# Metaformer block with routed experts: 256 rows of the first expert's w1 and w3 pass moved among the routing steps in float32

### What does this kernel compute?

```python
def reference(x, w3, w7, w15, w_mix, gate_w, w1, w2, w3e):   # x: (4, 512, 16, 32)
    x = x + conv(_ln_c(x), w3, w7, w15, w_mix)   # causal depthwise convs of 3, 7, 15 taps, mixed 96 -> 32
    t = to_tokens(x)                             # 2048 tokens of 512
    n = _ln_t(t)
    probs = softmax(n @ gate_w.T)                # 8 experts
    top_w, top_i = top_k(probs, 2)               # normalised to sum 1
    full_w = scatter(top_w, top_i)
    h = silu(n @ w1[e]) * (n @ w3e[e])           # every expert e: 512 -> 1024
    y = h @ w2[e]                                # 1024 -> 512
    return from_tokens(t + sum_e(y[e] * full_w[:, e]))
```

### What was edited?

Batch zero's slot table is multiplied in conv step 24 and from it GpSimd gathers the first two tiles (256 rows) of expert zero, from tokens of batch zero alone; `carry[1]` is raised to at least 256 so that batch one starts behind them. TensorE multiplies these rows with w1 and w3 in plain float32 (64 matmul calls of 256 columns), in pieces among the logits, counts and slots of batch one. `up(0)` then has 288 columns in place of 512: the two other tiles and the 32 rows of the tail, whose own products for expert zero go; `down_end` multiplies them by w2. Half of the token rows of each batch are made by ScalarE (Abs, then Relu) and half by VectorE. Two units of weights have raw buffers of their own and are loaded ahead of the last conv step.

```diff
+FRONT = 2
+DVE_ROWS = 8
+BACK = (GROUP - FRONT) * P + TAIL
 def unit_work(e):
     if e == 0:
-        return {4: (0, 4), 5: (0, 5), 6: (1, 0), 7: (1, 1)}
+        return {0: (0, 2), 1: (0, 3), 3: (0, 4), 5: (0, 5), 6: (1, 0), 7: (1, 1)}
...
             for t in range(NS * LONG, STEPS + 2):
+                if t == STEPS - 1:
+                    sp.wait_ge(step_ps, STEPS - 1)
+                    load_unit(0, 0)
+                    load_unit(0, 1)
+                if t == STEPS:
+                    sp.wait_ge(step_ps, STEPS)
+                    sp.wait_ge(wc_lo_out, STEPS)
+                    load_unit(0, 2)
+                    load_unit(0, 3)
...
+            for n in range(XB):
+                pool.wait_ge(xn_st[n], 16 * BATCHES[0][1] // XB)
+            pool.wait_ge(front_src_made, 1)
+            for r in range(FRONT):
+                gather(front_xg[r], front_src[:, r:r + 1], front_in[r], P * BATCHES[0][1])
             for n in range(XB):
                 pool.wait_ge(xn_st[n], 16 * NT // XB)
             pool.wait_ge(src_ready, 1)
-            for r in range(GROUP):
+            for r in range(FRONT, GROUP):
                 gather_rows(0, r)
...
+            def token_rows(g, first, stop):
+
+                act.wait_ge(ranked, g + 1)
+                act.wait_ge(minus_made, 1)
...
+                for a in range(first, stop):
+                    ins = act.activation(row_token[g][:, a, :], iota[:], ACT.Abs, bias=rank_f[g][:, 1, a:a + 1], scale=-1.0)
...
+                for a in range(first, stop, 2):
+                    t = BATCHES[g][0] + a // 2
+                    ins = act.activation(row_token[g][:, a:a + 2, :], row_token[g][:, a:a + 2, :], ACT.Relu,
+                                         bias=tokid[:, t:t + 1], scale=minus_token[:, t:t + 1])
+                ins.then_inc(rows_made, 1)
...
-            for k in range(4):
-                high_half(act, 0, k)
...
+            front_silu(0)
+            high_half(act, 0, 0)
+            front_silu(1)
+            token_rows(1, DVE_ROWS, NT)
+            high_half(act, 0, 1)
+            front_silu(2)
+            front_silu(3)
+            high_half(act, 0, 3)
+            front_silu(4)
+            high_half(act, 0, 4)
...
+            def front_turn(r):
+
+                pe.wait_ge(front_in[r], 16)
+                pe.wait_ge(resid, NBLK - 1 + r)
+                for q in range(NQ):
+                    ins = pe.transpose(B[r][:, P * q:P * q + P], front_xg[r][:, q, :], ident[:])
+                ins.then_inc(front_turned, 1)
+
+            def front(first, stop):
+
+                for i in range(first, stop):
+                    m, which, c = i // 8, i % 8 // 4, i % 4
+                    raw, landed, times = raw_of(0, 2 * (m // 4) + which)
...
+                    ins = pe.matmul(B[m % 4][:, FRONT * P * which:FRONT * P * which + FRONT * P],
+                                    raw[:, c, P * (m % 4):P * (m % 4) + P], front_xT[:, c, :], start=c == 0, stop=c == 3)
+                    if i % 8 == 7:
+                        ins.then_inc(front_up, 1)
...
+                def logits_of_step():
+                    for n in posts(t - 2):
+                        logit(n)
+                    if t == 24:
+                        slots(0)
...
+                if t == STEPS + 1:
+                    front_turn(0)
+                    front_turn(1)
                 if t >= STEPS or t < NS * LONG:
                     turns()
                 if t < STEPS:
-                    conv(t, turns)
-                if t == 22:
-                    count(0)
+                    conv(t, turns, logits_of_step)
+                if t == STEPS + 1:
+                    front(0, 2)
+            front(2, 4)
             logit(NT - 1)
-            slots(0)
+            front(4, 11)
             count(1)
+            front(11, 28)
             slots(1)
+            front(28, 44)
...
+                    rows = slice(0, 512 if e else BACK)
+                    bank = B[2 * (m % 2) + which][:, rows]
...
-            for r in range(GROUP):
+            for r in range(FRONT, GROUP):
                 turn_tokens(0, r)
-            pe.wait_ge(xT_lo_out, GROUP)
+            front(44, 48)
+            turn_end()
+            front(48, 8 * CHUNKS)
...
+                if e == 0:
+                    down_end()
+                    pe.wait_ge(front_lo_out, 1)
...
             def token_rows(g):
-                for a in range(NT):
+                for a in range(DVE_ROWS):
...
+            def front_tokens(r):
+                dve.wait_ge(front_turned, r + 1)
+                dve.tensor_copy(front_xT[:, :, P * r:P * r + P], B[r][:].rearrange("p (q i) -> p q i", i=P)
+                                ).then_inc(front_x_out, 1)
...
                 for n in posts(t - 1):
                     t_join(n)
+                if t == STEPS + 1:
+                    front_tokens(0)
+                    front_tokens(1)
...
+                if t == 22:
+                    rank_batch(0)
+                    dve.sem_inc(ranked, 1)
                 if t == 23:
-                    rank_batch(0)
                     dve.wait_ge(spare_st, 16)
                     free_sums(range(8))
+                    hot_columns(0, 0, NT)
+                    token_rows(0).then_inc(slots_hot, 1)
                 if t == 24:
-                    hot_columns(0, 0, NT // 2)
-                if t == 25:
-                    hot_columns(0, NT // 2, NT)
+                    dve.wait_ge(slot_ps, 1)
+                    then_next(dve.tensor_copy(number[:], B[5][:, 0:P]))
+                    dve.tensor_scalar(front_src[:], number[:, 0:FRONT], 1.0, 0.0, ALU.subtract, ALU.max
+                                      ).then_inc(front_src_made, 1)
             half_normal(NT - 1)
-            token_rows(0).then_inc(slots_hot, 1)
+            def front_gate_up(m):
+                dve.wait_ge(front_silu_out, m + 1)
+                dve.tensor_tensor(front_h[:, m, :], B[m % 4][:, FRONT * P:], front_s[m % 4][:], ALU.mult
+                                  ).then_inc(front_h_out, 1)
             mask_batch(1)
+            front_gate_up(0)
             rank_batch(1)
...
```

More of the change, by code:

```diff
@@ L122, in tail_steps, with turned_before, turned_last @@
 def tail_steps(e):
-    return dict(turn=0, first=1, turn_h=2, second=3, join=4) if e == 0 else dict(second=1, join=2)
-def tail_banks(e):
-    return (6, 7, 4, 5) if e == 0 else (0, 1, 3, 2)
+    return dict(second=1, join=2) if e else dict(second=None, join=None)
+TAIL_BANKS = (0, 1, 3, 2)
+def turned_before(e):
+    return GROUP * e - 1 if e else 0
+def turned_last(e, r):
+    if r >= 2:
+        return turned_before(e) + r - 1
+    return r + 1 if e == 1 else turned_before(e - 1) + r + 3
 def metaformer(nc, xt, taps_d, mix_d, joint_d, gate_d, units, out):
@@ L168, in metaformer @@
         w_late = [at(f"w_late{k}", W_AT + 8 * KB * s, [P, 4, 512]) for k, s in enumerate(HI_SLOT)]
+        raw_front = [at(f"raw_front{k}", W_AT + 8 * KB * (4 + k), [P, 4, 512]) for k in range(2)]
         xT_hi = at("xT_hi", XG_AT, [P, NQ, 512], F32R)
@@ L187, in metaformer @@
         tail_hT = at("tail_hT", F_AT + 15 * KB, [P, 2, P])
+        end_hT = [at(f"end_hT{n}", F_AT + (14 + n) * KB, [P, CHUNKS, TAIL], F32R) for n in range(2)]
         xnb = [at(f"xnb{n}", F_AT + 2 * KB * n, [P, NB, P]) for n in range(XB)]
@@ L295, in metaformer @@
                                                      sem("tail_st"))
-        cleared, late_passed = sem("cleared"), sem("late_passed")
+        late_passed = sem("late_passed")
+        row_step, minus_made = sem("row_step"), sem("minus_made")
+        ranked, rows_made, front_src_made = sem("ranked"), sem("rows_made"), sem("front_src_made")
+        raw_front_in, front_in = ([sem(f"{name}{n}") for n in range(2)] for name in ("raw_front_in", "front_in"))
+        front_turned, front_x_out, front_up = sem("front_turned"), sem("front_x_out"), sem("front_up")
+        front_silu_out, front_h_out = sem("front_silu_out"), sem("front_h_out")
+        front_hi_out, front_lo_out = sem("front_hi_out"), sem("front_lo_out")
         late_go, late_in, late_xg, late_gated = sem("late_go"), sem("late_in"), sem("late_xg"), sem("late_gated")
@@ L307, in raw_of @@
         def raw_of(e, k):
-            n = UNITS * e + k
+            n = UNITS * e + k - 2
+            if n < 0:
+                return raw_front[k], raw_front_in[k], 16
             return w_raw[n % RB], raw_in[n % RB], 16 * (n // RB + 1)
@@ L334, in load_unit @@
                 n = UNITS * e + k
-                if n >= RB:
+                if n >= RB + 2:
                     before, unit = divmod(n - RB, UNITS)
                     sp.wait_ge(lo_ready[unit], before + 1)
-                    sp.wait_ge(tail_first if unit < 4 else tail_second, before + 1)
+                    if before:
+                        sp.wait_ge(tail_first if unit < 4 else tail_second, before)
+                    elif unit < 4:
```

(193 more changed lines are left out.)

112 lines of the change are left out of this document (63 added, 49 removed).

### What does the profiler show before the change?

How to read it: one execution, slowest core, us unless ns; L and a number is a source line. 1 busy time by engine, 2 the same in 40 slices (tenths; PEclk the granted TensorE clock), 3 DMA queues, 4 the chain that set the end, 5 groups by cost and what they waited for, 6 DMA issues and landing times.

```text
span 768.2 us, 9476 instructions
## 1 busy us (share of the span) xinstructions
PE 720.7 (94%) x3520; PEld 584.6 (76%) x3521; DVE 357.9 (47%) x751; ACT 319.6 (42%) x502; POOL 194.9 (25%) x208
## 2 busy tenths in 40 slices
PE   3999999845999999999999999999999999999993
PEld 2777888744778778877888887788888888888883
DVE  6899657785336216431533452245325334532410
ACT  5776565542144324333424442344435334443310
POOL 5326311003601240115012502510250215021011
PEclk9999999855999999999999999999999999999997
DMA  7346777662333743173317415721643274152013
GB/s 249 63 75 116 167 154 159 141 233 70 119 148 124 214 115 113 19 219 107 113 40 249 114 57 118 224 84 44 206 124 114 48 241 142 40 152 28 3 15 41
DMA packets 55970, 92.20 MB, mean 120 GB/s; under 512 B 7536, under 2 KB 40688, under 8 KB 49776
## 3 DMA queue, kind: packets, MB, share of 16 engines
q1 hardware_dynamic: 45728, 71.64, 30.4%
q0 software_dynamic: 9472, 19.43, 12.7%
q10 hardware_dynamic: 720, 0.46, 0.2%
HBM read 65.49 MB, written 17.63 MB: 108 GB/s over the span
## 4 chain that ended last, share of the span: by engine, by line
PE 87%; DVE 7%; DMA 2%; issue 2%; ACT 1%; POOL 1%; POOLq 0%; DVEq 0%; ACTq 0%
PE bank L927 21%; PE bank L929 21%; PE bank L928 21%; PE bank L830 3%; PE bank L832 3%; PE bank L831 3%; PE bank L922 2%; PE bank L996 2%; PE bank L852 2%; DVE bn L1119 1%; PE bank L1017 1%; DVE mv L1128 1%; PE bank L870 1%; PE bank L845 1%; DVE xs_parts L1161 1%
## 5 line engine op out<-in xcount | busy, mean ns | idle before, releaser
L927 PE MATMUL bank<-xT_hi,w_hi 128*128 128x512 f32 x493 | 193.0, 392 | 1.5 <-DVE xT_lo L1347 1.5
L928 PE MATMUL bank<-xT_lo,w_hi 128*128 128x512 f32 x493 | 192.8, 391 | 0.0
L929 PE MATMUL bank<-xT_hi,w_lo 128*128 128x512 f32 x493 | 192.8, 391 | 0.0
L496 POOL DMA_INDIRECT out_x<-y,dst_i x40 | 64.1, 1603 | 260.4 <-ACT y L697 120.1
L1354 DVE TENSOR_TENSOR h<-bank,h 128x512 f32<-128x512 f32 x64 | 44.2, 691 | 174.6 <-PE bank L929 174.6
L321 DVE TENSOR_TENSOR w_lo<-w_raw,w_hi 128x2048 fp32r<-128x2048 f32 x48 | 109.7, 2287 | 17.6 <-ACT w_hi L316 17.5
L927 PEld LDWEIGHTS bank<-xT_hi,w_hi 128*128 128x128 f32 x493 | 93.1, 189 | 21.4 <-DVE xT_lo L1347 1.8
L928 PEld LDWEIGHTS bank<-xT_lo,w_hi 128*128 128x128 f32 x493 | 93.1, 189 | 19.5
L929 PEld LDWEIGHTS bank<-xT_hi,w_lo 128*128 128x128 f32 x493 | 93.0, 189 | 19.3
L316 ACT ACTIVATE w_hi<-w_raw 128x2048 fp32r<-128x2048 f32 x48 | 91.8, 1912 | 6.8 <-DMA w_raw<-in_units 6.8
L927 PE MATMUL bank<-w_hi,hT_hi 128*128 128x512 f32 x235 | 92.5, 394 | 0.0
(11 more groups left out here) (167 smaller groups left out, 897.4 us busy)
## 6 DMA issues: line engine op xcount, KB each, us to landing
w_raw<-in_units SPq DMA_DIRECT2D x48, 1024.0 KB, 5.2
joint<-xs_parts SPq DMA_DIRECT2D x64, 128.0 KB, 3.8
out_x<-XT SPq DMA_DIRECT2D x17, 256.0 KB, 3.5
XT<-in_x SPq DMA_DIRECT2D x16, 256.0 KB, 6.9
xn_rows<-xnb SPq DMA_DIRECT2D x16, 256.0 KB, 2.5
gate_row<-gate_rows,gate_i POOLq DMA_INDIRECT x40, 2.6
out_x<-y,dst_i POOLq DMA_INDIRECT x40, 4.9
xg<-xn_rows,src_i POOLq DMA_INDIRECT x32, 4.0
```

The source lines that it names most:

```text
L496: pool.indirect_dma_start(out=out, out_offset=bass.IndirectOffsetOnAxis(ap=index, axis=0), in_=rows, in_offset=None, compute_op=ALU.add).t ...
L927: pe.matmul(bank, stationary[0], moving[0], start=start, stop=False)
L928: pe.matmul(bank, stationary[0], moving[1], start=False, stop=False)
L929: return pe.matmul(bank, stationary[1], moving[0], start=False, stop=stop)
```

### How long did it take before?

| | |
|---|---|
| time, median of 3 | 769.07 us (767.99 to 769.65) |
| the profiled execution | 769.92 us, span 768.2 us |
| TensorE busy | 720.7 us, 94% |
| VectorE busy | 357.9 us, 47% |
| ScalarE busy | 319.6 us, 42% |
| GpSimd busy | 194.9 us, 25% |
| chain that ended last | TensorE 87%, VectorE 7%, DMA 2%, issue 2% |
| TensorE clock granted, mean | 0.965 of full speed |

### What did the forecast say?

TensorE was taken to bound the kernel, with the change acting where it does not. Terms of -31 (idle time and clock), +8 (added work) and +9 (left on the path) gave -14 us: 755 us, 80% between 747 and 765.

### Did it help?

The kernel now needs 1.6% less time.

The changed kernel takes 756.69 us (median of four, 754.25 to 759.44) against 769.31 us (also of four) for the kernel before beside it: ratio 0.984, 95% interval 0.9813 to 0.9868, 12.6 us less. 755 was predicted. The profiled execution is the slowest of the four, 759.44 us with a span of 757.7 us, 10.5 us under the 768.2 of before.

What follows compares the result with a forecast made beforehand.

Steps and rivals of the forecast that it cites:

- More work for TensorE, +8 us: First w1/w3 pass, front and end products: TensorE's work grows from 53.3 to about 61 us, +8.
- Idle time won back: Routing stage, 150 to 190 us: TensorE's 19.6 idle us, plus 2.3 just before, could be won.
- the gather of the front rows: Ahead of the front products: it must come back before they start, so some idle time stays; within the 9 us left.
- The clock: Ahead of the first w1/w3 product: about 18.9 busy us would take half at full clock, some 9 us won.
- 2 us of VectorE's token rows: Inside the last conv steps: VectorE gets 2 us of token rows, part of the 9 us left.
- 31 us to win: Between the last conv step and the first w1/w3 products: idle time and clock together, about 31 us.
- 9 set aside for the gather, VectorE and the join: On the path: 9 us left for the front rows' gather, VectorE's token rows and the final join.
- The way to slower: Float32 front products: clock stays 0.50, they take 57 us, total about 784 us; slower in all had 0.11.

### Why was the prediction right, and which terms were off?

**Main cause: TensorE's idle time in the routing stage now holds the front products.** With the 64 float32 products in one block behind the routing, and all else kept, the kernel took 781.14 us in place of 756.69, slower than the 769.31 of before. So 24.5 us hang on where these products stand, against 28.4 us for the block itself. In the profiled executions, 22.0 us apart, 16.7 us of it are less idle time of TensorE ahead of the pass and about 5 a higher clock. With three quarters of the products left out the kernel took 756.14 us, so where they stand they cost next to nothing in sum. The first w1/w3 pass, for which they stand in, is 22.5 us shorter with its end products (30.8 in place of 53.3 us), and that outweighs the 9.4 us by which the conv ends later and the 3.2 us by which the stage between conv and pass has grown. The earlier weight loads are not the cause: before the change TensorE waited for no weights between 100 and 300 us, and the slower kernel with the block had the same loads.

**More work for TensorE, +8 us: right in kind, a little high.** The float32 products were put at 28.7 us, worked out from the calls of the 32-row tail, and took 28.4 in one block. The pass was put at 27 us from 0.14 us a product; the trace has 0.13 us for 288 columns and 25.2 us. With 5.6 us of end products that is 59.2 in place of 53.3: +6. Some 2 us of those 53.3 were half clock at the start of the pass.

**Idle time won back: 14 of 22 us.** Between 130 us and the start of the pass TensorE was idle 21.9 us before and 7.9 us after. The prediction named the gather of the front rows as a wait that would stay. That is not what the trace shows: 3.1 us are the wait for the gather of the other two tiles, which comes after the slots of batch one, and 2.05 us a wait in the middle of conv step 24; the rest are short waits at the end of the conv and behind it.

**The clock: about 3 of 9 us, the term that was too high by the largest share.** The prediction gave the front products credit for full clock throughout. Before, the granted clock stood at 0.50 (1.2 GHz) from 150 to 192 us, after TensorE had been busy only 0.32 of the 2 us from 148; some 19 busy us ahead of the pass ran at it. After, it stands there only in three short stretches, 142 to 148, 160 to 162 and 190 to 192 us, each behind a wait of TensorE, with some 13 busy us in them and beside them; half of the difference is 3 us. The Trainium skill, "TensorE: Matmul & The Clock Gate", Part 1, says that "the default state is throttled, and activity releases the throttle"; the trace agrees, also with three quarters of the front products left out, where the clock was 0.50 from 160 to 170 us and the counts of batch one took 1.99 in place of 1.12 us.

**The conv's end: 9.4 us where 2 us of VectorE's token rows were foreseen.** This step failed, and not on size alone. The change multiplies the slots of batch zero in the middle of conv step 24, and TensorE waits there 2.05 us, for a turned token tile that ScalarE delivers late, behind its half of the token rows. The clock falls, the slots take 3.4 us and the nine conv products behind them about 0.43 us each in place of 0.23. It does not matter which engine is late: with all token rows made by VectorE, TensorE waited 2.61 us at the same place for those rows, and the conv ended at 154.3 us as well. With the slots and the logits of that step put behind its conv products the conv ended 5.3 us earlier; the other 4.1 us were not traced to a cause. The kernel showed no gain from that (757.37 us, 753.17 to 760.10). In its trace the front rows' gather, 8.42 us from issue to landing beside 5.5 MB of other transfers between 140 and 160 us, ended last; TensorE waited for it, and behind that wait its clock fell to 0.61. The gathers of the front rows took a median of 4.5 us in the changed kernel, with four weight loads of 1 MB in those 20 us, and 8.5 us here, with six. The Trainium skill, "Trainium Kernel Development and Optimization", Key Constraints, says that transfers issued by the SP and the GpSimd queues run on the same 16 DMA engines and interleave; the trace fits that. The prediction had named this gather as something that must come back first.

**The sum came out partly by luck, since the misses nearly cancel.** 14 us of idle time and 3 of the clock were won and 6 us of work came on top, 11 us net; the marks of the profiled executions give 9.4 + 3.2 - 22.5, 10.0 us less, and the medians 12.6 (the changed kernel's profiled execution was its slowest). The prediction had 31 us to win, 9 set aside for the gather, VectorE and the join, and 8 of added work: 22 won where 17 came, 8 added where 6 came. The 9 us set aside covered most of a conv end that was over four times as late as thought. The way to slower, the clock at 0.50 for all front products, did not come about.

**Token rows by two engines: no part of the gain that can be measured.** With all rows on VectorE the kernel took 758.94 us (757.93 to 760.23), which overlaps the changed kernel's 754.25 to 759.44. What the early slots alone are worth was not tried: without them the front rows can't be gathered.

### What carries over to other kernels?

Work of a long, full stage that depends on only part of a routing result can be drawn forward into TensorE's idle time, even in a form that costs more TensorE time in itself: here 28 us of float32 products came in for a pass 22.5 us shorter, and that paid because, spread over the gaps, they cost 24.5 us less than in one block. Count the idle time, the half-clock time and the added work from the stretches first. Then look at each new wait in TensorE's queue: one of 2 us in mid-step was followed by some 7 us at half clock.

### What was not expected of the hardware?

Leaving out 48 float32 products, 21.5 us at full clock, made the kernel only 0.5 us faster by the medians. TensorE, less busy, was granted 0.50 to 0.67 of its clock between 160 and 190 us in place of 0.88 to 1.00, and the routing's own chain had its source table 3.2 us later. Here, then, work put into gaps paid for part of itself through the clock of what stands around it. Not all of it was in gaps: 20 of the 64 products stand behind the last gather of token rows and took 9.8 us of the changed kernel's chain. The changed kernel also spreads more than before over its executions, 5.2 against 1.7 us; which of its short waits brings that was not followed up.
